# Another order of VectorE's and ScalarE's work in the first two row blocks, with four tables built by ScalarE

## The edit

The order of the steps on VectorE and ScalarE up to row block 1 is another one. Four of the 16 unrounded tables, those of (1,1), (3,1), (5,1) and (7,1), are built by ScalarE in eight instructions each (`table_by_tile`), and no longer by VectorE. `compare(0, 0)` comes ahead of the first tables, `sums_and_factors` (small steps that stood ahead of them) behind `table(1, 0)`, and `compare(2, 0)`, `merge_c(2, 0)` and `masks(1, 0, 1)` behind the last `table_low`. TensorE turns f with transposes, not with matmuls by the identity; all 64 tiles of the mean of x are summed after that. The copies `fT` and `fQ` are each in two halves, the latter from SyncE's queue. The row block 1 transposes go in front of the fourth quarter's products of row block 0, not the third's.

```diff
--- before.py
+++ after.py
@@ -113,7 +113,6 @@
         vrep = prep[:, 10 * P:(10 + KE) * P].rearrange("p (k w) -> p k w", k=KE)
         fQ_h = fQ.rearrange("q (p h) -> q p h", h=HL)
         identf = sb("identf", [P, P], fp32)
-        inv_n = prep[:, 12 * P:13 * P]
         w32s = sb("w32s", [P, 2], fp32)
         b_cols = sb("b_cols", [P, 1], fp32)
         nf1 = sb("nf1", [P, T], fp32)
@@ -139,6 +138,7 @@
         sd = sb("sd", [P, 1], fp32)
         x1 = sb("x1", [P, 2, C], fp32)
         ym = sb("ym", [P, C], fp32)
+        inv_n = ym[:, :]
 
         bank = [ctx.enter_context(nc.psum_tensor(f"bank{k}", [P, 512], fp32)) for k in range(8)]
         tp_u16 = [bank[4 + k][:, :].bitcast(u16) for k in range(2)]
@@ -220,7 +220,12 @@
 
             for k in range(XP):
                 load_x(k)
-            sp.wait_ge(fT_loaded, 32)
+            for k in range(2):
+                sp.wait_ge(f_rows_ready, (k + 1) * FC // 2)
+                sp.dma_start(fQ[k * FC // 2:(k + 1) * FC // 2, :],
+                             f2row[0:1, k * N // 2:(k + 1) * N // 2].rearrange("o (q r) -> o q r", r=FW)
+                             ).then_inc(fT_loaded, 16)
+            sp.wait_ge(fT_loaded, 64)
             for k in CONV:
                 load_adj(0, k)
 
@@ -372,10 +377,12 @@
             act.wait_ge(dve_prep, 1)
             act.activation(e1[:, :, :], e1[:, :, :], ACT.Exp, scale=-1.0).then_inc(act_prep, 1)
 
-            act.wait_ge(f_rows_ready, FC)
-            act.dma_start(fT, f2row[P - 1:P, :].rearrange("o (t p) -> o t p", p=P)).then_inc(fT_loaded, 16)
-            act.dma_start(fQ, f2row[0:1, :].rearrange("o (q r) -> o q r", r=FW)).then_inc(fT_loaded, 16)
-            act.wait_ge(fT_loaded, 32)
+            for k in range(2):
+                act.wait_ge(f_rows_ready, (k + 1) * FC // 2)
+                act.dma_start(fT[k * T // 2:(k + 1) * T // 2, :],
+                              f2row[P - 1:P, k * N // 2:(k + 1) * N // 2].rearrange("o (t p) -> o t p", p=P)
+                              ).then_inc(fT_loaded, 16)
+            act.wait_ge(fT_loaded, 64)
             act.dma_start(f2row[P - 1:P, :].rearrange("o (q r) -> o q r", r=FW),
                           f2row[0:1, :].rearrange("o (q r) -> o q r", r=FW)).then_inc(f2_mended, 16)
             act.wait_ge(dve_prep, 4)
@@ -389,6 +396,15 @@
                 act.wait_ge(zt_ready[m], h + 1)
                 act.activation(z[:, h * BT:(h + 1) * BT, m, 0:C], zt[:, m], ACT.Copy, scale=1.0 / LO
                                ).then_inc(zhi_ready, 1)
+
+            def table_by_tile(h, m):
+                act.wait_ge(dve_prep, 8)
+                act.wait_ge(x_loaded[h * BT // (XQ * HL)], 16)
+                act.wait_ge(zlo_ready, 2 * h + m - 1)
+                for i in range(BT):
+                    t = h * BT + i
+                    last = act.activation(zt[:, m, i, :], x_all[:, t, :], ACT.Copy, scale=wj[:, m, t:t + 1])
+                last.then_inc(zt_ready[m], 1)
 
             def edge_bytes(r, k):
 
@@ -455,32 +471,37 @@
                     edge_bytes(ib + 2, 3)
                 normalised(ib - 1, 1 - par, reuse)
 
-            for m in range(2):
-                split_high(0, m)
             edge_bytes_first(0)
+            split_high(0, 0)
+            edge_bytes_first(2)
+            split_high(0, 1)
             split_high(1, 0)
-            edge_bytes_first(2)
+            table_by_tile(1, 1)
             split_high(1, 1)
             edge_bytes_first(1)
+            split_high(2, 0)
             edge_bytes_first(3)
+            split_high(2, 1)
+            split_high(3, 0)
+            table_by_tile(3, 1)
+            split_high(3, 1)
+            edge_bytes(1, 0)
+            split_high(4, 0)
             bank_out(0, 0, True)
-            for m in range(2):
-                split_high(2, m)
-            edge_bytes(1, 0)
-            for m in range(2):
-                split_high(3, m)
             edge_bytes(1, 2)
+            split_high(4, 1)
+            split_high(5, 0)
             edge_bytes(1, 1)
-            for h in (4, 5):
-                for m in range(2):
-                    split_high(h, m)
+            table_by_tile(5, 1)
+            split_high(5, 1)
+            split_high(6, 0)
             edge_bytes(1, 3)
+            split_high(6, 1)
+            split_high(7, 0)
+            table_by_tile(7, 1)
+            split_high(7, 1)
             bank_out(1, 1, True)
-            for m in range(2):
-                split_high(6, m)
             edge_bytes(2, 0)
-            for m in range(2):
-                split_high(7, m)
             edge_bytes(2, 2)
             edge_bytes(2, 1)
             act.wait_ge(ones_ready, 3)
@@ -570,22 +591,21 @@
             dve.tensor_scalar(tmp_b, f1, F2[:, :], 0.0, ALU.add, ALU.max).then_inc(dve_prep, 1)
             dve.tensor_scalar(nf1[:, :], f1, -1.0, None, ALU.mult).then_inc(dve_prep, 1)
 
-            dve.wait_ge(act_prep, 3)
-            dve.tensor_scalar(wj[:, :, :], wj[:, :, :], ZS * LO, None, ALU.mult).then_inc(dve_prep, 1)
-
...
+            def sums_and_factors():
+                for m in range(2):
+                    dve.tensor_scalar(z[:, :, m, C], wj[:, m, :], 1.0 / LO, None, ALU.mult).then_inc(dve_prep, 1)
...
             def table(h, m):
                 if h * BT % (XQ * HL) == 0 and m == 0:
@@ -753,68 +773,68 @@
                 bit_to_sign(piece_w[:, k % RING], src, 2 * (n % (G // 2)) + 1).then_inc(piece_ready, 1)
 
             dve.wait_ge(dve_prep, 7)
+            dve.wait_ge(f2_mended, 16)
+            compare(0, 0, True)
+            dve.wait_ge(act_prep, 3)
+            dve.tensor_scalar(wj[:, :, :], wj[:, :, :], ZS * LO, None, ALU.mult).then_inc(dve_prep, 1)
+            dve.wait_ge(dve_prep, 8)
             table(0, 0)
             table(0, 1)
-            dve.wait_ge(f2_mended, 16)
-            compare(0, 0, True)
             table_low(0, 0)
+            merge_c(0, 0, True)
             table(1, 0)
-            merge_c(0, 0, True)
+            sums_and_factors()
             table_low(0, 1)
-            table(1, 1)
+            table_low(1, 0)
             compare(0, 1)
-            table_low(1, 0)
             table(2, 0)
+            merge_c(0, 1)
+            table_low(1, 1)
             merge_a(0, 0)
-            table_low(1, 1)
+            table_low(2, 0)
             table(2, 1)
-            merge_c(0, 1)
+            table(3, 0)
             merge_a(0, 1)
+            table_low(2, 1)
+            merge_all_a(0)
+            table_low(3, 0)
             merge_all_c(0)
-            merge_all_a(0)
+            compare(1, 0)
+            table(4, 0)
             label(0, True)
-            table_low(2, 0)
-            table(3, 0)
-            compare(1, 0)
-            dve.wait_ge(mean_summed, 1)
+            table_low(3, 1)
+            table_low(4, 0)
+            table(4, 1)
+            table(5, 0)
             masks(0, 0, 0, True)
             merge_c(1, 0)
-            table_low(2, 1)
-            table(3, 1)
+            masks(0, 1, 0, True)
+            table_low(4, 1)
+            table_low(5, 0)
             compare(1, 1)
+            table(6, 0)
+            table_low(5, 1)
+            merge_c(1, 1)
+            masks(0, 2, 0)
             merge_a(1, 0)
-            table_low(3, 0)
-            table(4, 0)
-            masks(0, 1, 0, True)
-            table_low(3, 1)
-            table(4, 1)
-            merge_c(1, 1)
-            table_low(4, 0)
-            table(5, 0)
-            merge_all_c(1)
-            table_low(4, 1)
-            table(5, 1)
-            merge_a(1, 1)
-            masks(0, 2, 0)
-            merge_all_a(1)
-            table_low(5, 0)
-            table(6, 0)
-            label(1)
-            table_low(5, 1)
+            table_low(6, 0)
             table(6, 1)
-            masks(0, 3, 0)
-            table_low(6, 0)
             table(7, 0)
             table_low(6, 1)
-            table(7, 1)
+            merge_a(1, 1)
+            merge_all_c(1)
+            merge_all_a(1)
+            dve.wait_ge(mean_summed, 1)
+            dve.tensor_copy(xmean, bank[2][:, 0:C]).then_inc(mean_ready, 1)
+            masks(0, 3, 0)
+            label(1)
+            table_low(7, 0)
+            table_low(7, 1)
+            masks(1, 0, 1)
             compare(2, 0)
-            masks(1, 0, 1)
-            table_low(7, 0)
             merge_c(2, 0)
-            table_low(7, 1)
             merge_a(2, 0)
             compare(2, 1)
-            dve.tensor_copy(xmean, bank[2][:, 0:C]).then_inc(mean_ready, 1)
             row_block(1, 1, 0)
             with dve.Fori(1, T // 2 - 1) as q:
                 for par in range(2):
@@ -939,23 +959,17 @@
             pe.wait_ge(ones_ready, 3)
             pe.wait_ge(f_rows_ready, FC)
 
-            def mean(ts):
-                for t in ts:
-                    last = pe.matmul(bank[2][:, 0:C], inv_n, x_all[:, t, :], start=(t == 0), stop=(t == T - 1))
-                return last
-
```

(34 more changed lines are left out.)

## The program it belongs to

```python
# x: 8192 x 128, adj: 8192 x 8192 of zeros and ones (density about 0.001), all float32
# layer 0: graph attention on x, then residual and layer norm
in_fts = inlayer2 @ W1.T
f1, f2 = in_fts @ w2 + b2, in_fts @ w3 + b3
logits = adj * (f1[:, None] + f2[None, :])
bias = -1e9 * (1 - (adj > 0))
coefs  = softmax(leaky_relu(logits, 0.01) + bias, axis=1)
x = layernorm(x + coefs @ x)              # a row without an edge takes the mean of x
# layer 1: diffusion with adj in place of the eigenvectors
x_spec = adj.T @ (x * mass[:, None])
x_diff = adj @ (exp(-evals0 * t0) * exp(-evals1 * t1) * x_spec)
out = layernorm(x + x_diff)
```

## Where the time went without the edit

| what | before |
|---|---|
| median of 3 runs | 1943.21 us (1942.25 to 1943.87) |
| profiled execution, its own time / its span | 1943.28 us / 1941.5 us |
| busy share of the span: PE, DVE, ACT, POOL | 97%, 68%, 43%, 6% |
| 50 to 125 us: PE / DVE / ACT busy, of 75.00 us | 34.72 / 64.76 / 40.20 us |
| 200 to 300 us: PE / DVE / ACT busy, of 100.00 us | 100.00 / 96.39 / 71.50 us |
| granted clock, 75 to 85 us / 200 to 300 us | 0.73 / 1.00 |
| copy of the mended row (L379): issued at / time to landing | 42.00 us / 5.8 us |
| mean of one: table_low (L601), edge_bytes (L403), split_high (L390) | 1.22, 1.91, 1.05 us |

### Its profile

One profiled execution on the slowest core, in us unless ns is written; L12 is line 12 of the kernel. 1 busy time (PEld: TensorE's weight loads), 2 busy tenths in 40 slices (PEclk: granted clock), 3 DMA queues, 4 the chain that ended last, 5 costly groups with the idle time before them and its releaser, 6 DMA issues.

```text
span 1941.5 us, 46157 instructions
## 1 busy us (share of the span) xinstructions
PE 1884.9 (97%) x16848; PEld 1668.2 (86%) x16848; DVE 1313.5 (68%) x2710; ACT 831.4 (43%) x976; POOL 120.1 (6%) x206
## 2 busy tenths in 40 slices
PE   8479999999999999999999999999999999999999
PEld 4368888888888888888888888888888888888888
DVE  5889999999999999999993222232223555555553
ACT  0567677677677677677660100000001222222222
POOL 0001111111111111111110000000000000000000
PEclk9779999999999999999999999999999999999999
DMA  8569999999999999999986001400000211211111
GB/s 307 213 225 331 336 335 334 337 331 338 336 328 334 341 326 337 341 327 334 339 283 216 1 1 44 155 2 1 1 1 6 66 57 57 57 54 57 55 56 33
DMA packets 127258, 370.44 MB, mean 191 GB/s; under 512 B 12224, under 2 KB 65664, under 8 KB 94432
## 3 DMA queue, kind: packets, MB, share of 16 engines
q1 hardware_dynamic: 126896, 369.28, 54.2%
q0 software_dynamic: 160, 0.20, 0.1%
q10 hardware_dynamic: 144, 0.10, 0.1%
HBM read 327.49 MB, written 41.94 MB: 190 GB/s over the span
## 4 chain that ended last, share of the span: by engine, by line
PE 95%; DVE 3%; issue 1%; ACT 0%; DMA 0%; SPq 0%; DVEq 0%; ACTq 0%
PE bank L980 46%; PE bank L1019 23%; PE bank L1035 23%; PE bank L934 2%; PE bank L966 2%; DVE z_region L601 1%; DVE misc L595 1%; DVE misc L609 0%; ACT misc L403 0%; DMA z_region<-in_in2T 0%; PE bank L944 0%; DVE misc L617 0%; DVE misc L644 0%; ACT z_region L390 0%; DVE misc L627 0%
## 5 line engine op out<-in xcount | busy, mean ns | idle before, releaser
L980 PE MATMUL bank<-z_region,misc 128*128 128x258 f16 x8192 | 921.1, 275 | 19.1 <-DVE misc L644 14.0
L980 PEld LDWEIGHTS bank<-z_region,misc 128*128 128x128 fp8e4 x8192 | 806.0, 98 | 123.3 <-issue 14.6
L403 ACT ACTIVATE misc<-stage_region 128x2048 uint8<-128x2048 f32 x252 | 474.1, 1905 | 106.8 <-DVE misc L632 87.6
L1019 PE MATMUL bank<-y_region,f_region 128*128 128x256 f16 x4096 | 447.5, 273 | 4.2 <-DVE misc L836 2.2
L1035 PE MATMUL bank<-stage_region,f_region 128*128 128x256 f16 x4096 | 447.3, 273 | 0.0
L1019 PEld LDWEIGHTS bank<-y_region,f_region 128*128 128x128 fp8e4 x4096 | 400.6, 98 | 51.1 <-issue 4.7
L1035 PEld LDWEIGHTS bank<-stage_region,f_region 128*128 128x128 fp8e4 x4096 | 400.7, 98 | 46.5
L609 DVE TENSOR_SCALAR misc<-f_region,nf 128x4096 uint8<-128x4096 f32 x128 | 300.7, 2349 | 0.0
L644 DVE TENSOR_SCALAR misc<-misc 128x512 uint32<-128x512 uint32 x448 | 172.3, 420 | 20.8 <-issue 12.7
L506 ACT ACTIVATE misc<-bank 128x256 f32<-128x256 f32 x32 | 9.7, 390 | 390.9 <-PE bank L1019 390.9
L644 DVE TENSOR_SCALAR f_region<-z_region 128x2048 uint32<-128x2048 uint32 x44 | 53.1, 1225 | 157.8 <-PE bank L1019 157.8
(11 more groups left out here) (93 smaller groups left out, 964.7 us busy)
## 6 DMA issues: line engine op xcount, KB each, us to landing
stage_region<-in_adj SPq DMA_DIRECT2D x256, 1024.0 KB, 7.3
aq_d<-misc SPq DMA_DIRECT2D x64, 256.0 KB, 3.6
lt_d<-misc SPq DMA_DIRECT2D x64, 256.0 KB, 7.5
z_region<-aq_d SPq DMA_DIRECT2D x16, 1024.0 KB, 8.0
misc<-lt_d SPq DMA_DIRECT2D x64, 256.0 KB, 2.6
z_region<-in_in2T SPq DMA_DIRECT2D x8, 1024.0 KB, 15.7
y_region<-in_x SPq DMA_DIRECT2D x4, 1024.0 KB, 17.5
xt<-in_x SPq DMA_DIRECT2D x64, 64.0 KB, 2.9
```

Source lines behind the costliest of these rows:

```text
L403: act.activation(a[:, SLOT[k], :], stage[:, k, :], ACT.Copy, scale=float(3 << 2 * k)).then_inc(a_ready, 1)
L980: last = pe.matmul(acc(par, m), m_8[:, m, k % 2, i // HL, :, i % HL], z[:, t, m, 0:Z], start=(t == 0), stop=(t == T - 1))
L1019: last = pe.matmul(bank[4 - 4 * par + jt // 2][:, (jt % 2) * 2 * C:(jt % 2 + 1) * 2 * C], piece[:, k % RING, r, jt // HL, :, jt % HL], y[: ...
```

## Measured

New time over old: 0.9934, so faster.

| what | before | changed |
|---|---|---|
| median | 1942.81 us (4 runs, 1942.25 to 1943.87) | 1930.22 us (4 runs, 1928.69 to 1931.58) |
| ratio to before, 95% interval | | 0.9934 (0.992 to 0.9949) |
| span of the profiled execution | 1941.5 us | 1928.3 us |
| VectorE, first long instruction to the end of the last table_low | 47.66 to 119.05 us | 47.56 to 101.82 us |
| row block 2 transposes start | 130.85 us | 115.17 us |

A forecast was written before the change was run, and what follows sets the result against it. VectorE's chain to the last table_low was taken to set the pace; losing 4.9, 8.6 less about 2, and 3.8 us made about 15, less 2 to 3 taken back: transposes 12.5 us earlier, 1930.7 us, between 1926.5 and 1937.5.

The forecast's parts named there:

- The bound: From 119 us TensorE never waits; ahead of that VectorE sets the pace; the end moves with row block 2's transposes.
- Four tables at 1.23 us to ScalarE, 4.9 us: VectorE's chain up to the last table_low loses four tables, 4.9 us; ScalarE has room, about 2.3 us each.
- strongest slower way: ScalarE's pieces take 0.5 us each, delaying every merge and label; VectorE never catches up: about 1949 us; chance of slower 0.04.
- Waits, 8.6 us less 2 that come back: VectorE's waits for ScalarE up to the last table_low, 3.2, 2.5 and 2.9 us, mostly close: 8.6 us less about 2.
- The steps moved behind the last table_low, 3.8 us, less 2 to 3 us taken back: A compare, a merge and two masks leave VectorE's chain, 3.8 us; 2 to 3 us taken back behind it.
- The row block 2 transposes near 118 us: TensorE's transposes of row block 2 start near 118 us, 12.5 us earlier than the 130.85 us before.
- The start gives next to nothing: f is turned some 3 us earlier, but the first compare waits for the mended row, landing near 46.7 us.

The follow-up runs named there:

- run 80: Not a label of a run: the words are part of "had run 80 products", which TensorE did without a wait in the kernel before, at 1942.81 us.

## Review

### Why the prediction came out right, and which term was not

The main cause of the 12.6 us: in row block 0 VectorE set the pace, and its chain from the first long instruction to the last table_low (the step that completes the table for TensorE) shrank from 71.4 to 54.3 us. 7.75 us of that is busy time, since the four tables, a compare, a merge and two masks left the chain and 2.3 us of small steps came in; 9.4 us is idle time, 8.6 us of it waits for ScalarE, that the new order closed. With the four tables put back on VectorE and the new order kept, the kernel took 1934.78 us, so 8.0 us of the 12.6 come without them. Of the 17.1 us, 14.7 are left when row block 3 starts, and from there to the second stage TensorE works without a gap, as before.

- **The bound.** The forecast was that TensorE never waits behind the last table_low, and that the end moves with the start of the row block 2 transposes. The second half held in the main: these start 15.7 us earlier, row block 3's products 14.74 us, and the first product of the second stage 14.73 us. The first half did not: TensorE, which had run 80 products without a wait before, now waited 1.2 us for masks and 0.5 us for the label of each of row blocks 2 and 3. VectorE and ScalarE set its pace for two row blocks more.
- **Four tables at 1.23 us to ScalarE, 4.9 us.** Right in the new order: with them put back on VectorE alone the kernel took 1934.78 us, 4.6 us more than 1930.22, and the row block 2 transposes came 5.2 us later. But it is the order that makes them worth it: with the tables moved in the kernel before and nothing else the time was 1948.62 us, 5.9 us more than before. 4.1 us of that stand in the trace at row block 2; 1.7 us came in the second stage, at the lower clock that the last section tells of. In the old order ScalarE did table, split and byte conversions in a row while VectorE's merge stood behind them, and VectorE's waits for ScalarE grew from 8.6 to 16.9 us. The prediction had added this term as though it were separate from the waits; it isn't. This is also the mechanism of its strongest slower way, which it tied to pieces of 0.5 us; they took 0.31 us (2.45 us for eight), and in the old order that was enough. By the Trainium skill, page "ScalarE: Activation LUTs", section "What ACT_TABLE_LOAD costs", one instruction takes 186 ns and 0.833 ns a column, 93 ns more for a scale read from a column, and 93 ns less back to back; that gives an estimate of 0.29 us for 128 columns. The trace agrees, with its 0.31 us.
- **Waits, 8.6 us less 2 that come back.** Right in kind, and too small: all 8.6 us closed in the stretch up to the last table_low, with 0.8 us of smaller gaps, and only 1.6 us of waiting for a byte conversion is left, behind it. Against that the small steps, which came into the stretch with 2.3 us, had no term in the sum.
- **The steps moved behind the last table_low, 3.8 us, less 2 to 3 us taken back.** This is the term that was mis-sized: it leaves 1 to 2 us for the row block 2 transposes. With the compare and the merge (3.0 us of it) put back ahead, these came at 114.97 instead of 115.17 us: for them the move is worth nothing. What sets them is row block 1's label, then its transposes, its way out through ScalarE, three byte conversions in 5.5 us and the merge behind them, and a compare fits beside that on either side of the last table_low. Further on the run with the steps put back came 1.2 us later to the second stage, and its byte conversions had waited 4.2 us for stores of merged bytes between 115 and 162 us, not 1.4 us; its median, 1930.63 us, does not resolve that, and whether the move is the cause is not shown. From the last table_low to the row block 2 transposes it took 11.8 us before and 13.4 us now, so 1.6 us came back.
- **The row block 2 transposes near 118 us.** They started at 115.17, 2.8 us ahead of the forecast: 1.2 us because the last table_low ended at 101.82 and not near 103 us, 1.6 us because 13.4 and not 15 us lay behind it. Two losses behind them, which the prediction did not have, brought the sum back. The next row block took 15.2 us instead of 14.5: a byte conversion waited 1.4 us for the store of the merged bytes, while the DMA engines were at a share of 0.97 for that row block, 0.83 before. And in the profiled execution 1.5 us went between the start of the second stage and the end: at a lower clock the stage's first 2048 products took 225.4 us, 223.75 before (the last section has the rows). So it is partly luck that 1930.2 us is so near to 1930.7.
- **The start gives next to nothing.** Right: f was turned 3 us earlier (42.1 against 45.2 us), and VectorE stood for 4.7 us until the mended row was there, at 47.6 us; 46.7 had been forecast, with 5.8 us to landing where it took 6.5. With the start of before put back, and all else as changed, the time was 1929.02 us, no slower. The 4.7 us are real room: with the first two tables done in them the kernel took 1927.28 us.

What was not run: the new order alone with the old start, the place of `sums_and_factors` by itself, and the row block 1 transposes ahead of the third quarter, where they stood before. In the new order row block 1's label is ready at 99.5 us, 4.1 us after the third quarter's products ended (95.4 us), so in the old place they would have kept these 32 products waiting too; at the loop's 14.08 us for 128 products that is an estimate of 3.5 us of TensorE's work, and how much of it the end would have seen is not shown. The gain of the order on VectorE and ScalarE is thus not separated from this move on TensorE.

### What to carry to other kernels

Where two engines feed each other in a fixed order, moving work from the busier to the idler one pays only if the idler's next results are not already being waited for: the same four tables were worth 4.6 us of gain in one order and 5.9 us of loss in the other (4.1 us of it up to row block 2's transposes). Reorder first, until the busy engine's idle time is gone, and then move work. Before crediting a step that is moved behind a milestone, ask which chain sets the next milestone: here it was a chain through ScalarE, and moving 3.0 us of VectorE's steps behind the last table_low did not bring the next transposes forward.

### What the hardware showed that was not expected

At the border of the loop over row blocks and the stage behind it (adj.T @ y) TensorE idles for 2.02 or 2.03 us in each kernel. In the profiled execution of the changed kernel the granted clock was 0.65 in the 4 us behind it, a mix of 1.2 and 2.4 GHz, and 26 products were done where the kernel before, at 1.00, did 39. The rows are of the changed kernel, then of the kernel before (from and to, us, busy us of PE, PEld, DVE, ACT and POOL with their instructions, granted clock, DMA share, GB/s):

```profile
1027.00:1031.00 4.00, 4.00 (x26) 3.06 (x25) 0.47 (x3) 0.79 (x2) 1.12 (x3) 0.65 1.01 343
```

```profile
1042.00:1046.00 4.00, 4.00 (x39) 3.59 (x38) 0.33 (x2) 0.71 (x2) 1.12 (x3) 1.00 0.96 330
```

The first group of that stage, 2048 products, took 223.75 us before and 225.4 us in the changed kernel. With the tables back on VectorE, with the old start, and with the compare ahead it took 223.7 us again, behind the same gap; with the first two tables in the wait, and with the tables moved alone in the old order, it took 225.4. Three of seven profiled executions thus lost 1.7 us and four did not; what decides it is not shown. A part of the spread of 2 to 4 us among the runs of one kernel may be this, and so may a part of any difference of 1 or 2 us between two medians here; one profile of each kernel cannot show how much. The Trainium skill, page "TensorE: Matmul & The Clock Gate", Part 1, section "What's actually happening", says that a gate sets the array's clock by how busy the array has recently been, and that it looks at times that are not tied to the kernel's; the trace agrees, as far as it goes: behind the same idle time of 2.0 us the clock fell in some executions and not in others.
